# Rows fetched one by one from two queues: 96 from each per two chunks, and a gather for 64 partitions

### Which function is being tuned?

```python
def _egnn_conv(x, src, dst, edge_attr, W_msg, W_edge, W_root, b):
    msg = x[src] @ W_msg + edge_attr @ W_edge
    agg = jax.ops.segment_max(msg, dst, num_segments=x.shape[0])
    agg = jnp.where(jnp.isneginf(agg), 0.0, agg)
    return agg + x @ W_root + b

h = jnp.maximum(_layernorm(x, axis=-1), 0.0)
c1 = jax.nn.leaky_relu(_egnn_conv(h, src, dst, edge_attr, W1_msg, W1_edge, W1_root, b1))
c2 = jax.nn.leaky_relu(_egnn_conv(c1, src, dst, edge_attr, W2_msg, W2_edge, W2_root, b2))
return x + c2
```

### Which lines change?

In the odd chunk, too, group 6 now has a block that is partly fetched row by row: GpSimd gathers it for partitions 0 to 63, and partitions 64 to 127 are single-row DMAs. Of the 192 rows of two chunks each queue issues 96. SyncE issues 56 rows (of the next even chunk) while the odd chunk is worked on, where it issued 40, and 24 plus 16 in the even chunk, where it issued 24; the 16 wait for the odd chunk's stored maxima. ScalarE issues 12 rows after each of the four hot copies, in both chunks, where it issued 8; in the even chunk it now waits, after the first copy, for the odd chunk's stored maxima and for the first step of the even chunk. VectorE waits for the added semaphores ahead of group 6.

```diff
--- before.py
+++ after.py
@@ -88,9 +88,13 @@
 HOT_GROUPS = [g for g in HOT if g != ROWWISE]
 BLOCKS = len(HOT_GROUPS)
 BATCH = 16
-IDS_PARTS = ((0, 72), (72, P))
-SYNC_FETCHES = (((0, 16, 0), (16, 16, 1), (32, 8, 3)), ((72, 16, 2), (88, 8, 3)))
-SCALAR_FETCHES = (((40, 8, 0), (48, 8, 0), (56, 8, 1), (64, 8, 1)), ((96, 8, 2), (104, 8, 2), (112, 8, 3), (120, 8, 3)))
+SCALAR_BATCH = 12
+GATHERED = P // 2
+IDS_EARLY = 104
+SYNC_EARLY = ((0, 0, 16, 0), (0, 16, 16, 1), (0, 32, 16, 2), (0, 48, 8, 3))
+SYNC_LATE = ((0, 104, 16, 4), (0, 120, 8, 3), (1, 64, 16, 5))
+SCALAR_EARLY = tuple((0, 56 + SCALAR_BATCH * q, SCALAR_BATCH, q) for q in range(BLOCKS))
+SCALAR_LATE = tuple((1, 80 + SCALAR_BATCH * q, SCALAR_BATCH, BLOCKS + q) for q in range(BLOCKS))
 EDGE_BANKS = (0, 1, 2, 3, 4, 0, 1, 2, 3, 4, 0, 1, 2, 3)
 HOT_TILE_BANK = 5
 
@@ -152,7 +156,7 @@
         tile_no = sb("tile_no", [P, NODE_TILES, P], bf16)
         dst_sb = sb("dst_sb", [P, STEPS], i32)[:, :]
         warm = sb("warm", [P, 1])
-        row_ids = sb("row_ids", [1, P], i32)
+        row_ids = sb("row_ids", [1, P + P - GATHERED], i32)
         tile_row_i = sb("tile_row_i", [P, NODE_TILES], i32)
         tile_row = sb("tile_row", [P, NODE_TILES], bf16)
         hot_sb = sb("hot_sb", [P, 2, BLOCKS * P], i32)
@@ -269,8 +273,8 @@
         meta_in = [sem("meta_in0"), sem("meta_in1")]
         ea_in = [sem("ea_in0"), sem("ea_in1")]
         gathered = [sem(f"gathered{s}") for s in range(2 * CHUNK_GROUPS)]
-        sync_rows_in = [sem(f"sync_rows_in{b}") for b in range(4)]
-        scalar_rows_in = [sem(f"scalar_rows_in{b}") for b in range(4)]
+        sync_rows_in = [sem(f"sync_rows_in{b}") for b in range(6)]
+        scalar_rows_in = [sem(f"scalar_rows_in{b}") for b in range(2 * BLOCKS)]
         ids_in = [sem("ids_in0"), sem("ids_in1")]
         edge_ready = sem("edge_ready")
         hot_ready = sem("hot_ready")
@@ -323,13 +327,14 @@
 
         def fetch_rows(eng, fetch, landed):
 
-            first, count, part = fetch
+            half, first, count, part = fetch
+            at = first + (P - GATHERED if half else 0)
             _, rows = nc.values_load_multi_w_load_instructions(
-                row_ids[0:1, first:first + count], engines=[eng.engine],
+                row_ids[0:1, at:at + count], engines=[eng.engine],
                 min_val=0, max_val=NODE_ROWS - 1,
                 skip_runtime_bounds_check_because="src holds node numbers, as for the indirect gathers")
             for p, row in enumerate(rows, first):
-                eng.dma_start(ring_step(ROWWISE, HOT[ROWWISE])[p:p + 1, :], y_table[bass.ds(row, 1), :]
+                eng.dma_start(ring_step(half * CHUNK_GROUPS + ROWWISE, HOT[ROWWISE])[p:p + 1, :], y_table[bass.ds(row, 1), :]
                               ).then_inc(landed[part], 16)
 
         def past(n):
@@ -395,24 +400,32 @@
             def edge_round(i, m):
                 for half in range(2):
                     if half == 0 and not first_round(i):
-                        sp.wait_ge(ids_in[1], 16 * (m - layer))
+                        sp.wait_ge(ids_in[1], 32 * (m - layer))
                         sp.nop(nofuse=True)
-                        for fetch in SYNC_FETCHES[1]:
+                        for fetch in SYNC_LATE:
+                            if fetch[0] == 1:
+                                sp.wait_ge(maxima_stored[1], 32 * m)
+                                sp.wait_ge(steps_done, CHUNK * 2 * m + 1)
+                                sp.nop(nofuse=True)
                             fetch_rows(sp, fetch, sync_rows_in)
                     sp.wait_ge(hot_tile_ready, 2 * m + half + 2)
                     load_hot(bass.ds(2 * i + half + 2, 1), half)
                     if not last_round(i):
-                        first, end = IDS_PARTS[half]
+                        first, end = (IDS_EARLY, P) if half else (0, IDS_EARLY)
                         sp.dma_start(row_ids[0:1, first:end],
                                      hot_src[bass.ds(2 * i + 2, 1), 0, BLOCKS * P + first:BLOCKS * P + end]
                                      ).then_inc(ids_in[half], 16)
+                        if half:
+                            sp.dma_start(row_ids[0:1, P:2 * P - GATHERED],
+                                         hot_src[bass.ds(2 * i + 3, 1), 0, BLOCKS * P + GATHERED:HOTS * P]
+                                         ).then_inc(ids_in[1], 16)
                     if half == 1 and not last_round(i):
                         sp.wait_ge(maxima_stored[0], 32 * (m + 1))
                         sp.wait_ge(steps_done, CHUNK * (2 * m + 1) + 1)
                         sp.nop(nofuse=True)
                         sp.wait_ge(ids_in[0], 16 * (m - layer + 1))
                         sp.nop(nofuse=True)
-                        for fetch in SYNC_FETCHES[0]:
+                        for fetch in SYNC_EARLY:
                             fetch_rows(sp, fetch, sync_rows_in)
 
                     for first, end in ((0, CHUNK_FIRST), (CHUNK_FIRST, CHUNK)):
@@ -521,6 +534,13 @@
                                 if g == ROWWISE and HOT[g] == j and half == 0 and not first_round(i):
                                     continue
                                 t = g * GROUP + j
+                                if g == ROWWISE and HOT[g] == j and not first_round(i):
+                                    pool.indirect_dma_start(
+                                        out=ring_step(slot, j)[0:GATHERED, :], out_offset=None, in_=y_table[:, :],
+                                        in_offset=bass.IndirectOffsetOnAxis(ap=meta_sb[0:GATHERED, half, t:t + 1],
+                                                                            axis=0),
+                                    ).then_inc(gathered[slot], 16)
+                                    continue
                                 pool.indirect_dma_start(
                                     out=ring_step(slot, j), out_offset=None, in_=y_table[:, :],
                                     in_offset=bass.IndirectOffsetOnAxis(ap=meta_sb[:, half, t:t + 1], axis=0),
@@ -727,9 +747,9 @@
                         place_hot(1 - half)
                         fetches = []
                         if half == 0 and not first_round(i):
-                            fetches = list(SCALAR_FETCHES[1])
+                            fetches = list(SCALAR_LATE)
                         if half == 1 and not last_round(i):
-                            fetches = list(SCALAR_FETCHES[0])
+                            fetches = list(SCALAR_EARLY)
                         for q in range(BLOCKS):
                             hots = BLOCKS * (2 * m + half) + q + 1
                             act.wait_ge(hot_ready, hots)
@@ -743,7 +763,10 @@
                                     act.nop(nofuse=True)
                                     act.wait_ge(ids_in[0], 16 * (m - layer + 1))
                                 if half == 0 and q == 0:
-                                    act.wait_ge(ids_in[1], 16 * (m - layer))
+                                    act.wait_ge(maxima_stored[1], 32 * m)
+                                    act.wait_ge(steps_done, CHUNK * 2 * m + 1)
+                                    act.nop(nofuse=True)
+                                    act.wait_ge(ids_in[1], 32 * (m - layer))
                                 if q == 0:
                                     act.nop(nofuse=True)
                                 fetch_rows(act, fetches[q], scalar_rows_in)
@@ -939,10 +962,16 @@
                     if g == ROWWISE and half == 0:
                         dve.wait_ge(gathered[slot], 16 * ((GROUP - 1) * (m + 1) + layer + 1))
                         if not first_round(i):
-                            for landed in (*sync_rows_in, *scalar_rows_in):
+                            for landed in sync_rows_in[:5]:
                                 dve.wait_ge(landed, 16 * BATCH * (m - layer))
+                            for landed in scalar_rows_in[:BLOCKS]:
+                                dve.wait_ge(landed, 16 * SCALAR_BATCH * (m - layer))
                     else:
                         dve.wait_ge(gathered[slot], 16 * (GROUP - (g in HOT_GROUPS)) * (m + 1))
+                    if g == ROWWISE and half == 1 and not first_round(i):
+                        dve.wait_ge(sync_rows_in[5], 16 * BATCH * (m - layer))
+                        for landed in scalar_rows_in[BLOCKS:]:
+                            dve.wait_ge(landed, 16 * SCALAR_BATCH * (m - layer))
                     dve.wait_ge(edge_ready, CHUNK_GROUPS * (2 * m + half) + g + 1)
                     nc.vector.tensor_tensor(ring_group(slot)[:, 0:own], ring_group(slot)[:, 0:own],
                                             edge_bank(slot)[:, 0:own], ALU.add).then_inc(msg_ready, 1)
```

### What did one profiled run look like?

How to read it: one execution, slowest core, us unless ns; L and a number is a source line. 1 busy time by engine, 2 the same in 40 slices (tenths; PEclk the granted TensorE clock), 3 DMA queues, 4 the chain that set the end, 5 groups by cost and what they waited for, 6 DMA issues and landing times. The chain is left out here.

```text
span 3549.7 us, 91566 instructions
## 1 busy us (share of the span) xinstructions
PE 3327.1 (94%) x24911; PEld 2637.9 (74%) x24911; DVE 3084.4 (87%) x5372; ACT 367.1 (10%) x803; POOL 2655.9 (75%) x2812
## 2 busy tenths in 40 slices
PE   5999999999999999999599999999999999999990
PEld 5777777777777777777487777777777777777770
DVE  7999999998898988989669988898898998898982
ACT  7200000000000000000220000000000000000000
POOL 7777777777777777777767777777777777777775
PEclk7999999999999999999679999999999999999995
DMA  6334443334343333333323434333343333333333
GB/s 198 99 105 123 117 119 109 115 109 115 109 115 110 114 110 114 112 112 113 113 80 110 115 110 115 111 113 112 112 112 112 112 112 112 112 112 112 112 113 105
DMA packets 193879, 402.51 MB, mean 113 GB/s; under 512 B 83583, under 2 KB 89407, under 8 KB 193567
## 3 DMA queue, kind: packets, MB, share of 16 engines
q0 software_dynamic: 90752, 146.13, 19.8%
q1 hardware_dynamic: 96158, 254.38, 19.6%
q10 hardware_dynamic: 6912, 1.34, 0.2%
HBM read 240.14 MB, written 161.46 MB: 113 GB/s over the span
## 5 line engine op out<-in xcount | busy, mean ns | idle before, releaser
L524 POOL DMA_INDIRECT ring<-y_table,meta_sb x2634 | 2496.3, 948 | 818.4 <-issue 800.3
L1146 PE MATMUL psum<-y_parts,search_space 128*128 128x288 bf16 x21952 | 2767.6, 286 | 7.7 <-DVE search_space L870 7.7
L1146 PEld LDWEIGHTS psum<-y_parts,search_space 128*128 128x128 bf16 x21952 | 2156.5, 99 | 529.8 <-DVE search_space L870 7.9
L870 DVE TENSOR_TENSOR search_space<-psum,tile_no 128x6272 bf16<-128x6272 bf16 x448 | 1530.0, 3416 | 4.8 <-ACT tile_no L762 4.8
L972 DVE SCALAR_TENSOR_TENSOR ring<-ring,cut 128x96 f32<-128x96 f32 x3135 | 990.0, 316 | 62.1 <-DVE ring L972 0.5
L947 DVE TENSOR_TENSOR ring<-ring,psum 128x288 f32<-128x288 f32 (+1 forms) x784 | 386.3, 493 | 244.0 <-DMA ring<-y_table,meta_sb 208.0
L1133 PE MATMUL psum<-w_edge_sb,ea 128*128 128x288 f32 (+1 forms) x1568 | 508.9, 441 | 1.8 <-ACT root_sb L685 1.8
L738 ACT COPY y_and_h<-psum 128x288 f32<-128x288 f32 x448 | 178.5, 398 | 2560.9 <-PE psum L1146 1489.6
L1133 PEld LDWEIGHTS psum<-w_edge_sb,ea 128*128 128x128 f32 x1568 | 267.9, 190 | 101.8 <-issue 2.2
L1142 PEld LDWEIGHTS psum<-w_edge_sb,ea 128*128 128x128 f32 x896 | 167.8, 190 | 108.7 <-ACT y_and_h L738 65.2
L954 DVE TENSOR_REDUCE ring<-y_and_h 128x96 f32<-128x288 f32 x448 | 213.4, 476 | 33.4 <-ACT y_and_h L738 33.4
(11 more groups left out here) (87 smaller groups left out, 306.2 us busy)
## 6 DMA issues: line engine op xcount, KB each, us to landing
maxima<-ring SPq DMA_DIRECT2D x112, 960.0 KB, 3.9
ring<-y_table ACTq DMA_DIRECT2D x3456, 0.4 KB
ring<-y_table SPq DMA_DIRECT2D x3456, 0.4 KB
ea<-ea_t SPq DMA_DIRECT2D x114, 448.0 KB
maxima<-ring SPq DMA_DIRECT2D x112, 384.0 KB, 2.7
ring<-y_table,meta_sb POOLq DMA_INDIRECT x2634
hot_sb<-hot_src SPq DMA_DIRECT2D x114, 256.0 KB
y_table<-y_and_h SPq DMA_DIRECT2D x18, 240.0 KB, 2.8
```

Of the source, the lines that this page charges most:

```text
L524: pool.indirect_dma_start(out=ring_step(slot, j), out_offset=None, in_=y_table[:, :], in_offset=bass.IndirectOffsetOnAxis(ap=meta_sb[:, ha ...
L870: nc.vector.tensor_tensor(wide[:, q, :, :], hot_ids(half).bitcast(bf16)[:, q * P:(q + 1) * P].unsqueeze(1).to_broadcast((P, NODE_TILES, P) ...
L1146: last = nc.tensor.matmul(hot_bank(half, q), wide[:, q, k, :], y_parts[:, k, :, :].rearrange("p s d -> p (s d)"), start=False, stop=k == N ...
```

### How fast was the old version?

| what | value |
|---|---|
| time, median of 3 | 3551.45 us (3547.48 to 3554.11) |
| the profiled execution: its time, its span | 3551.57 us, 3549.7 us |
| TensorE matmul, weight load | 3327.1 us (94%), 2637.9 us (74%) |
| VectorE | 3084.4 us (87%) |
| GpSimd | 2655.9 us (75%) |
| ScalarE | 367.1 us (10%) |
| mean granted TensorE clock | 0.967 of full speed |
| single-row DMAs from SyncE, from ScalarE | 3456, 3456 |

### What did the forecast say?

GpSimd's gathers bound the kernel before; after the change, a loop of SyncE's rows, late stores and ScalarE's copies would. It adds 4.0 us to each of 54 rounds, 216 us on 3551: forecast 3765 us, range 3620 to 3850.

### Did it help?

New time over old: 1.1007, so slower.

| | before | after |
|---|---|---|
| time, median | 3551.61 us (3547.48 to 3554.11, 4 runs) | 3906.49 us (3903.92 to 3918.23, 4 runs) |
| span of the profiled execution | 3549.7 us | 3905.8 us |
| TensorE, VectorE, GpSimd busy | 94%, 87%, 75% | 88%, 79%, 68% |
| mean granted TensorE clock | 0.967 | 0.938 |

The ratio is 1.1007, 95% interval [1.0982, 1.1032]: 355 us slower. The forecast was 3765 us, range 3620 to 3850.

The account below looks back on a forecast made before the run.

Parts of the forecast that it names:

- GpSimd's pace as the bound before: Kernel before: GpSimd's 47 gathers per round of two chunks, 1.25 us each, set the pace at 58.8 us a round.
- The gain from the half gather: GpSimd's one smaller gather of 47: saves at most 0.47 us a round, 25 us over 54 rounds.
- The late stores: SyncE's queue: 56 rows take 26.0 us, so the odd chunk's maxima stores go out 5 us late.
- ScalarE's chain of copies: ScalarE, even chunk: after the stores land, three steps of twelve rows and a copy, 5.9 us each, before the fourth copy ends.
- the size of the loop: SyncE's rows through stores, ScalarE's copies and the even chunk's end: 4.0 us more per round, 216 us over 54 rounds.
- the landing of the stores: Odd chunk's maxima stores, awaited by ScalarE: they land 3.9 us after going out, near 1028 us.
- the 56 rows with the gap behind them: SyncE's row stretch ahead of the odd stores: 26.0 us at 0.464 us a row, ending at 1023.9 us.
- the three steps of ScalarE: ScalarE, even chunk: 4.6 us for twelve rows, 0.9 of index loads and a 0.4 copy make 5.9 us each.
- the scan part behind the fourth copy: VectorE, even chunk's end: 8.9 us to the last scan step, less 1.0 of waits that go; end near 1053.9 us.

### Why the direction was right and the size wrong

The main cause of the 355 us: 16 more rows in SyncE's queue ahead of the odd chunk's stores, and 4 more rows in ScalarE's queue ahead of each hot copy, stand one behind the other in a loop, tied together by ScalarE's new wait for those stores. With just these 16 and 32 rows a round left out, and all the rest of the change in place, the kernel took 3546.3 us, ratio 0.9988 [0.9979, 0.9998] to before. The same kernel moved 158 packets on the instruction queue where the changed one moved 412 (before: 32). That the rows and not such fetches cost the time is argued from the lengths of the stretches: twelve of ScalarE's rows took 4.5 to 4.8 us, and eight took 3.03, which makes 4.55 for twelve.

**GpSimd's pace as the bound before: right for most rounds.** The forecast had GpSimd set every round of the kernel before, at 58.8 us, one gather each 1.25 us. It did in about forty of 54. Some ten of the first rounds took 57.3 us: over 344.19 us, six of them, TensorE was busy without a gap and set the pace.

**The gain from the half gather: inside the forecast, near its lower end.** The forecast let the gain lie between nothing and 25 us. With the half gather alone the kernel took 3553.5 us, ratio 0.9992 [0.9983, 1.0002]: the gather for 64 partitions took 904 ns, one for 128 took 947, so the gain was at most 2.3 us. The Trainium skill, page "DMA: Bandwidth & Descriptors", section "Anatomy of one DMA — SWDGE (gpsimd) path", says that a lot of descriptors can be emitted before the incremental cost shows up. This trace agrees: half as many rows, 4.5% less time.

**The late stores, right.** The forecast had 56 rows take 26.0 us and the stores go out behind them; they took 26.49 us. The stores went out 2.0 us after the odd chunk's last step and not 5, because that chunk itself ended later: in it, too, VectorE waited for copies behind twelve rows (1.35 and 2.87 us), which the forecast had left out. These waits lie beside SyncE's 56 rows and so didn't lengthen the loop. With 40 rows ahead of the stores and the rest of the change kept, the kernel took 3785.1 us, 121 us back.

**ScalarE's chain of copies, right.** A step of twelve rows and a copy was put at 5.9 us; the trace has 6.1 and 5.8. With 8 rows per copy and the 56 rows kept, the kernel took 3731.3 us, 175 us back. The wait by itself isn't the cost: added alone to the kernel before, where stores are prompt and steps short, it left the time at 3557.2 us, ratio 1.0002 [0.9992, 1.0011].

**What failed: the size of the loop, and in it most of all the landing of the stores.** The forecast added up 56.0 us from the start of SyncE's 56 rows to the end of the even chunk, 4.0 us more than before, and 54 rounds by 4.0 us made 216. In the trace this way took 58.3 us. The term most in error is the landing, put at 3.9 us, the median for one store of 960 KB in the kernel before. There the second store, of 384 KB, went out 2.7 us behind the first; with both late they went out back to back, and had landed 4.9 us after the first was issued (1519.02 to 1523.96). The other terms were short by less: the 56 rows with the gap behind them took 26.7 us for 26.0, the three steps of ScalarE 18.3 for 17.7, the scan part behind the fourth copy 8.2 for 7.9; the forecast's roundings made up 0.5 us. So a round grew by 6.2 us where both kernels run steadily in the first layer. It grew by 7.1 us in the second, where the rows took 27.2 us and the landing 5.2. A third part lies in the kernel before, whose ten early rounds at 57.3 us made it 15 us faster than 58.8 us a round would have. In sum the rounds of the first layer took 178 us more and those of the second 185, where the forecast had 108 each.

**Where my picture was too simple in the tests.** I expected 3600 us of the kernel in which ScalarE no longer waits for the stores and writes its 48 rows of the even chunk aside, and 3670 us of the one with 8 rows per copy; they took 3741.6 and 3731.3. In the second layer both held rounds of 64.2 to 64.5 us. There SyncE's queue was a bound of its own: 56 rows, two stores, two loads, some 6 us without an issue, 40 rows, and then the even chunk's stores and the hot_sb load, late behind them, on whose landing the next rows hang. I had priced one loop, and there were two close behind each other. Only with both stretches cut did either go away.

### What carries over to other kernels?

Rows issued one by one from a queue cost nothing only as long as nothing behind them in that queue is waited for; price them by what stands behind them (here a store and a copy), at 0.38 to 0.48 us a row. A wait that costs nothing today is a coupling: find what its producer's queue will hold tomorrow, and add up the whole cycle, with the landing of all transfers that go out together and not the median of one. And before work is taken off an engine, measure one smaller instruction: halving the partitions of a gather saved 4.5% of it.

### What was not expected of the hardware?

- An indirect gather for 64 partitions took 904 to 908 ns, one for 128 partitions 947 to 951 ns, over all these kernels.
- Right behind the late stores, SyncE's plain loads took 1.0 to 1.15 us each to issue, where they took 0.35 before. In the rounds looked at this went with two stores issued within 1.0 us of each other, and not with lateness alone: where the second store followed 2 us or more behind the first, the loads took 0.35 to 0.38 us.
- In the second layer SyncE then issued nothing for 5.5 to 6.1 us before its next rows; in the first layer for 1.9 us, as in the kernel before. With the stores on time and 40 rows ahead of them, both layers have the short pause. Why the two layers differ was not settled.
- The instruction queue moved 412 packets after, 32 before, 160 with 8 rows per copy, 158 with both stretches cut. The Trainium skill, page "Runtime: NRT & Kernel Launch", section "Instruction fetch mechanics", says that a taken branch whose target isn't in the window held forces a fetch. The larger count in the kernel with more instructions in its loops fits that, but no run here shows that a branch caused it, or what a fetch costs. The count doesn't go with the long pause: the kernel with 160 packets has it in the second layer, the one with 411 (40 rows ahead of the stores) has not.
- TensorE's granted clock over a round was 0.97 and 0.95 in two rounds of the kernel after, where six stretches of 120 us of before show 1.00. A hot block behind a wait of 4.05 us took 7.73 us where others take 6.17. It lay off the loop, since ScalarE came to its result later still.
